# QR factor and sign pivots by panels of 16 columns on VectorE

### What does this kernel compute?

```python
def _L1_cond_ref(x, cond, P, W, b):        # P is 288 x 64
    U, _ = jnp.linalg.qr(P)
    R = _rotation(cond, W, b)              # expm of a skew 64 x 64 matrix
    z = jnp.einsum('btn,nd->btd', x, U)
    z_rot = jnp.einsum('btd,bde->bte', z, R)
    return x + jnp.einsum('btd,nd->btn', z_rot - z, U)
...
h = _L0_cond_ref(x, ...)   # attention, then 4 experts
h = _L1_cond_ref(h, ...)
h = _L2_cond_ref(h, ...)
h = _L3_cond_ref(h, ...)
```

### Which lines change?

The matrix is worked on in four panels of 16 columns. Both halves of 128 partitions and the spread panel (16 rows of 16 entries on every partition, and the partition's own row behind them) lie in one PSUM bank, so that a step inside a panel needs VectorE alone: a reciprocal, the weights, a product of up to 16x15 entries and its subtraction; a pivot step has one instruction more. Between panels TensorE transposes what is done, VectorE keeps it, TensorE makes the next panel and spreads it. Two of the QR's panels are in L0's attention and what precedes it, the other two in expert 0, and the pivots follow behind them. The products that nobody reads leave the beats; those around the transposes behind L0's attention write another bank. The row maxima run less far ahead of the beats. Some loads of small tables move.

```diff
+PB = 16
+PANELS = D // PB
+D_AT, OWN_AT, PRODUCT_AT = 0, PB * PB, PB * PB + PB
+FIXES = 4
+STEP_SLOTS = 0.56
...
-DENSE_FROM = 46
...
-    places = [("pre", 1), ("pre", 2)] + [("start", i) for i in range(4)] + [("bounce", 0)] * 4 + [("max", 2 * i + 1) for i in range(7)]
-    left = D - 1 - len(places)
-    places += [("beat", 0, 53 * i // left) for i in range(left)]
+    def steps(what, k, first, *places):
+        for i, place in enumerate(places):
+            put(place, "step", what, k, first + i)
+
+    def hand_on(what, k, turned, updated, spread):
+        put(turned, "turn_panel", what, k)
+        put(turned, "keep_rows", what, k)
+        put(updated, "update", what, k)
+        put(updated, "mask", what, k + 1)
+        put(spread, "spread", what, k + 1)
+
+    def beat(b):
+        return "beat", 0, b
+
     put(("pre", 0), "gram", 0)
-    for j, place in enumerate(places):
-        put(place, "step", j)
-    for i, beat in enumerate(FIX_AT):
-        put(("beat", 0, beat), "fix", i)
+    put(("pre", 0), "mask", "qr", 0)
+    put(("pre", 0), "spread", "qr", 0)
+    steps("qr", 0, 0, *[("pre", 0)] * 2, *[("start", i) for i in range(4)], *[("bounce", 0)] * 6, *[beat(b) for b in (16, 20, 24, 28)])
+    hand_on("qr", 0, beat(32), beat(35), beat(38))
+    steps("qr", 1, 0, *[beat(41 + 22 * i // PB) for i in range(PB)])
+    hand_on("qr", 1, beat(63), ("tail", 0), ("tail", 1))
 
     hidden_places = []
     for e in range(E):
         hidden_places += [("fc1", e, m) for m in range(MH)]
-        hidden_places += [("fc2", e, t, k) for t in range(TB) for k in range(3)] if e < E - 1 else [("fc2", e, 0, 0)]
-    chain = [("pivot", j) for j in range(D)] + [("turn", k) for k in range(TURNS)]
-    for i, item in enumerate(chain):
-        put(hidden_places[(i + 1) * len(hidden_places) // len(chain) - 1], *item)
+        hidden_places += [("fc2", e, t, k) for t in range(TB if e < E - 1 else 2) for k in range(3)]
+    hidden_places.pop()
+    at = [0.0]
+
+    def later(slots):
+        place = hidden_places[int(at[0])]
+        at[0] += slots
+        return place
+
+    steps("qr", 2, 0, *[later(STEP_SLOTS) for _ in range(PB)])
+    at[0] = int(at[0]) + 1
+    hand_on("qr", 2, later(1), later(1), later(0))
+    steps("qr", 3, 0, *[later(STEP_SLOTS) for _ in range(PB)])
+    for i in range(FIXES):
+        at[0] = int(at[0]) + 1
+        put(later(0), "fix", i + 1)
+    put(later(1), "mask", "lu", 0)
+    put(later(0), "spread", "lu", 0)
+    for k in range(PANELS):
+        steps("lu", k, 0, *[later(STEP_SLOTS) for _ in range(PB)])
+        if k < PANELS - 1:
+            at[0] = int(at[0]) + 1
+            hand_on("lu", k, later(1), later(1), later(0))
+    for k in range(TURNS):
+        put(later(1), "turn", k)
...
-    ahead, lead = per - 1, per + per // 2
+    ahead, lead = per - 1, per + per // 4
     if beat < 0:
         return ahead
-    return min(per * NG, ahead + 1 + beat + min(3 * (beat + 1) // 4, lead - ahead))
+    return min(per * NG, ahead + 1 + beat + min((beat + 1) // 2, lead - ahead))
...
-            def product_for_nobody(beat):
-
-                bank = open_bank(pe, ("nobody", beat), 4 + beat % 2)
-                half = N // 2
-                mmul(bank[:, 0:half], kT[:, 1, 0, 0:P], kT[:, 1, 1, 0:half], start=True, stop=True).then_inc(*bank_filled(("nobody", beat)))
-                mmul(bank[:, half:N], kT[:, 1, 0, 0:P], kT[:, 1, 1, half:N], start=True, stop=True).then_inc(*read("nobody", beat))
...
-                if l == 0:
-                    mmul(bank, kT[:, 0, 0, 0:P], kT[:, 0, 1, :], start=True, stop=True)
...
             def gram_product(i):
 
-                bank = open_bank(pe, ("gram", i), HH_BANK)
-                pe.wait_ge(*(on("columns_orthogonal") if i else on("columns_loaded")))
+                bank = open_bank(pe, ("gram", 1) if i else ("qr",), HH_BANK)
+                if i:
+                    pe.wait_ge(*on("columns_orthogonal"))
+                    for c in range(NC3):
+                        done = mmul(bank[0:D, 0:D], v_c[:, c, :], v_c[:, c, :], start=(c == 0), stop=(c == NC3 - 1))
+                    done.then_inc(*bank_filled(("gram", 1)))
+                    return
+                pe.wait_ge(*on("first_constants_loaded"))
+                mmul(bank[0:D, PRODUCT_AT:PRODUCT_AT + D], eye[0:D, 0:D], eye[0:D, 0:D], start=True, stop=True)
+                pe.wait_ge(*on("columns_loaded"))
                 for c in range(NC3):
-                    done = mmul(bank[0:D, 0:D], v_c[:, c, :], v_c[:, c, :], start=(c == 0), stop=(c == NC3 - 1))
-                done.then_inc(*bank_filled(("gram", i)))
-
-            def schur_row(j):
-
-                bank = open_bank(pe, ("HH", j), HH_BANK)
-                if j == 0:
-                    pe.wait_ge(*on("first_constants_loaded"))
-                    pe.wait_ge(*on("schur_constants_loaded"))
-                pe.wait_ge(*on("schur_reduced", j - 1))
-                mmul(bank[0:D, 0:D + 1], eye[0:D, j:j + 1].to_broadcast([D, D]), schur[:, j:j + D + 1], start=True,
-                     stop=True).then_inc(*bank_filled(("HH", j)))
+                    done = mmul(bank[D:P, PRODUCT_AT:PRODUCT_AT + D], v_c[:, c, :], v_c[:, c, :], start=(c == 0), stop=(c == NC3 - 1))
+                done.then_inc(*bank_filled(("qr",)))
+
+            def spread(what, k):
+
+                if (what, k) == ("qr", 0):
+                    pe.wait_ge(*on("one_set"))
+                pe.wait_ge(*on("panel_masked", (what, k)))
+                if what == "qr":
+                    done = mmul(factor[:, D_AT:OWN_AT], one[D:P, :].to_broadcast([D, P]), masked[D:P, :], start=True, stop=True)
+                else:
+                    for half in (slice(0, D), slice(D, P)):
+                        done = mmul(factor[half, D_AT:OWN_AT], one[half, :].to_broadcast([D, D]), masked[half, :], start=True, stop=True)
+                done.then_inc(*sig("panel_spread", (what, k)))
+
+            def turn_panel(what, k):
+
+                pe.wait_ge(*on("panel_done", (what, k)))
+                columns = slice(0, (k + 1) * PB)
+                if what == "qr":
+                    nc.tensor.transpose(factor[columns, 0:D], inverted[D:P, columns], eye[D:P, D:P])
+                    done = nc.tensor.transpose(factor[columns, D:3 * D], scaled[:, columns], eye)
+                else:
+                    done = nc.tensor.transpose(factor[columns, 0:P], scaled[:, columns], eye)
+                done.then_inc(*sig("panel_turned", (what, k)))
+
+            def update(what, k):
+
+                pe.wait_ge(*on("panel_rows_kept", (what, k)))
+                rows, columns = slice(0, (k + 1) * PB), slice((k + 1) * PB, (k + 2) * PB)
+                own = factor[:, OWN_AT:OWN_AT + PB]
+                if what == "qr":
+                    mmul(own, eye, unreduced[:, columns], start=True, stop=False)
+                    done = mmul(own, rows_kept[rows, D:3 * D], rows_kept[rows, columns], start=False, stop=True)
+                else:
+                    right = slice(D + columns.start, D + columns.stop)
+                    for half, others in ((slice(0, D), right), (slice(D, P), columns)):
+                        mmul(own[half, :], eye[:, half], unreduced[:, columns], start=True, stop=False)
+                        done = mmul(own[half, :], rows_kept[rows, half], rows_kept[rows, others], start=False, stop=True)
+                done.then_inc(*sig("panel_made", (what, k + 1)))
...
-            def pivot_row(j):
-
-                bank = open_bank(pe, ("LU", j), HH_BANK)
-                pe.wait_ge(*on("rows_reduced", j - 1))
-                mmul(bank[0:D, j:D], eye[0:D, j:j + 1].to_broadcast([D, D]), W[:, j:D], start=True, stop=True).then_inc(*bank_filled(("LU", j)))
...
-                    if l == 0 and beat >= DENSE_FROM:
-                        product_for_nobody(beat)
...
-                products_for_nobody(("before", l, "T2"), 8)
+                products_for_nobody(("before", l, "T2"), 8, HH_BANK if l else 4)
...
             def gram_kept(i):
-                bank = filled(dve, "gram", 0)
-                v.tensor_copy(schur[:, 0:D], bank[0:D, 0:D]).then_inc(*read("gram", 0))
-                wait_read(dve, "gram", 0)
-                dve.sem_inc(*sig("schur_reduced", -1))
-
-            def step(j):
-
-                bank = filled(dve, "HH", j)
-                if j == 0:
-                    dve.wait_ge(*on("schur_constants_loaded"))
-                weights, window = bank[0:D, 2 * D:3 * D], schur[:, j + 1:j + 1 + D]
-                lin_step(v.reciprocal(hh[:, 0:1], bank[0:D, 0:1]))
-                lin_step(v.scalar_tensor_tensor(out=weights, in0=hh[:, 0:1].to_broadcast([D, D]), scalar=limit[:, j:j + 1],
-                                                in1=bank[0:D, 1:D + 1], op0=ALU.max if j % 2 else ALU.min, op1=ALU.mult))
```

(146 more changed lines are left out.)

61 lines of the change are left out of this document (28 added, 33 removed).

### Where does the old version spend its time?

How to read it: one execution, slowest core, us unless ns; L and a number is a source line. 1 busy time by engine, 2 the same in 40 slices (tenths; PEclk the granted TensorE clock), 3 DMA queues, 4 the chain that set the end, 5 groups by cost and what they waited for, 6 DMA issues and landing times.

```text
span 688.0 us, 9379 instructions; the slowest of 8 cores (672.4 to 688.0 us)
## 1 busy us (share of the span) xinstructions
PE 575.9 (84%) x3208; PEld 392.8 (57%) x3208; DVE 394.2 (57%) x1091; ACT 271.3 (39%) x431; POOL 181.5 (26%) x175
## 2 busy tenths in 40 slices
PE   4768489889998999899998895378999998667887
PEld 2445243445665677687776774254444687454467
DVE  5578556664435555767658647569661534557431
ACT  6401134333425434606326222204686370415733
POOL 2400033200013352634616314001331161203513
PEclk9968869998999999999999999579999999969999
DMA  7670851100312020331702300456220430452100
GB/s 186 163 199 7 163 121 43 48 24 23 110 33 88 0 79 1 98 118 35 217 1 72 95 12 8 125 169 133 71 62 19 124 95 12 127 149 62 44 1 19
DMA packets 28749, 54.28 MB, mean 79 GB/s; under 512 B 3578, under 2 KB 15262, under 8 KB 28702
## 3 DMA queue, kind: packets, MB, share of 16 engines
q1 hardware_dynamic: 27676, 51.97, 28.1%
q10 hardware_dynamic: 1026, 1.71, 0.9%
HBM read 45.47 MB, written 7.37 MB: 77 GB/s over the span
## 4 chain that ended last, share of the span: by engine, by line
PE 51%; DVE 25%; DMA 8%; ACT 7%; issue 6%; SPq 2%; DVEq 1%; POOL 0%; ACTq 0%
PE ps L591 6%; DVE mx L1501 4%; PE ps L571 4%; PE ps L478 4%; PE ps L538 3%; PE ps L479 3%; PE ps L480 3%; PE ps L622 3%; PE ps L850 3%; PE ps L852 2%; PE ps L851 2%; PE ps L564 2%; DMA qT<-xhat 2%; DMA kT<-parts 2%; DMA stage<-in_L_w 2%
## 5 line engine op out<-in xcount | busy, mean ns | idle before, releaser
L1501 DVE TENSOR_REDUCE mx<-ps 128x1 f32<-128x512 f32 x160 | 103.8, 686 | 50.2 <-PE ps L538 42.0
L1334 ACT ACTIVATE pT<-ps 128x512 f32<-128x512 f32 x160 | 90.4, 597 | 104.2 <-PE ps L571 98.9
L1159 POOL TENSOR_TENSOR w_l<-stage,w_h 128x1152 fp32r<-128x1152 f32 (+1 forms) x21 | 49.9, 2380 | 201.5 <-ACT w_h L1277 201.5
L1165 POOL TENSOR_TENSOR hid_l<-hid,hid_h 128x512 fp32r<-128x512 f32 (+1 forms) x54 | 66.6, 1234 | 111.7 <-ACT hid_h L1372 111.0
L538 PE MATMUL ps<-kT,qT 128*128 128x512 f32 x160 | 69.6, 467 | 24.6 <-DMA kT<-parts 22.2
L571 PE MATMUL ps<-qT,kT 128*128 128x512 f32 (+1 forms) x192 | 67.3, 392 | 5.2 <-DMA qT<-xhat 4.3
L850 PE MATMUL ps<-w_h,hid_h 128*128 128x288 f32 x198 | 64.0, 323 | 2.2 <-DVE w_l L1472 2.2
L1370 ACT ACTIVATE hid<-ps,b 128x512 f32<-128x512 f32 (+1 forms) x54 | 35.1, 649 | 71.7 <-PE ps L482 71.7
L852 PE MATMUL ps<-w_h,hid_l 128*128 128x288 f32 x198 | 59.4, 300 | 0.0
L851 PE MATMUL ps<-w_l,hid_h 128*128 128x288 f32 x198 | 59.4, 300 | 0.0
L591 PE MATMUL ps<-pT,vals 128*32 128x512 f32 (+1 forms) x384 | 56.4, 562 | 1.9 <-ACT pT L1334 1.5
(11 more groups left out here) (256 smaller groups left out, 1062.6 us busy)
## 6 DMA issues: line engine op xcount, KB each, us to landing
stage<-in_L_w SPq DMA_DIRECT2D x24, 576.0 KB, 4.4
mod_columns<-in_mod_columns SPq DMA_DIRECT2D x6, 864.0 KB, 8.3
kT<-parts SPq DMA_DIRECT2D x12, 288.0 KB
stage<-in_L_w_qkv SPq DMA_DIRECT2D x6, 432.0 KB, 3.6
stage<-in_L_w SPq DMA_DIRECT2D x6, 432.0 KB, 4.8
qT<-parts SPq DMA_DIRECT2D x8, 288.0 KB
stage<-in_w_skew SPq DMA_DIRECT2D x6, 384.0 KB, 4.0
mod_gate<-in_mod_gate SPq DMA_DIRECT2D x6, 324.0 KB, 10.1
```

The costliest lines, as they stand in the source:

```text
L1165: gp.tensor_tensor(hid_l[:, m, 0:n], hid[m % 3][:, 0:n], hid_h[:, m, 0:n].bitcast(F32), ALU.subtract).then_inc(*sig("hidden_low", (l, e, m)))
L1334: run(pT[:, step % 2, j * N:(j + 1) * N], bank, ACT.Exp, scale=SCALE).then_inc(*read(l, "S", beat))
L1501: v.tensor_reduce(mx[g % 2][:, t * G + j:t * G + j + 1], bank, AX_X, ALU.max).then_inc(*read(l, "M", k))
```

### How long did it take before?

| what | value |
|---|---|
| median of 3 runs | 689.46 us (687.35 to 690.84) |
| the profiled execution, its own time | 689.79 us |
| its span, slowest core (core 1) | 688.0 us |
| spans of the 8 cores | 672.4 to 688.0 us |
| TensorE busy | 575.9 us (84%) |
| VectorE busy | 394.2 us (57%), 1091 instructions |
| ScalarE busy | 271.3 us (39%) |
| GpSimd busy | 181.5 us (26%) |
| chain that ended last: TensorE, VectorE, DMA, ScalarE | 51%, 25%, 8%, 7% |

### What was expected?

The prediction took TensorE to set the pace in L0's beats and VectorE to become the limit in the experts. It summed 689 - 32 (beats) + 18 (experts) to 675 us, range 659 to 690.

### Did it help?

Slower: a run takes 4.9% more time than it did.

| what | before | after |
|---|---|---|
| median | 688.47 us (687.35 to 690.84, 4 runs) | 722.83 us (722.5 to 724.42, 4 runs) |
| ratio, 95% interval | | 1.0493 (1.0454 to 1.0532) |
| span of the slowest core | 688.0 us (core 1) | 720.7 us (core 5) |

A forecast was written before the change was run, and what follows sets the result against it.

The forecast's parts named there:

- TensorE limits L0's beats, which give back 32 us: L0's beats: TensorE sets the pace, 96 of 106 us busy, VectorE is no limit at 60; 32 us come off.
- the 35 us that the forecast added up: L0's beats: filler about 13 us plus 4 for pairs, row products about 9, their waits for VectorE 9.
- The fear that the clock falls in the beats without filler: L0's beats: TensorE's clock falls, half the gain goes, experts grow by 25 us, giving 698 us; slower had chance 0.12.
- A pivot step costs 1.25 us on VectorE against 1.4 before: Experts: two instructions of 0.26 us, three near 0.2 us, with gaps 1.25 us; the pivots save some 8 us.
- VectorE's total of 175 us against a stage of 155 us, so the stage grows by 18: Experts: 100 us busy, some 35 us waits and gaps, about 40 us added; TensorE under 140 us, VectorE becomes the limit.

### Why was the prediction wrong: a forecast of 675 us, 722.8 us measured?

The forecast was that L0's attention gives back 32 us, since TensorE loses its filler (products that nobody reads) and the small products that spread a row, and that the experts grow by 18 us, since VectorE gets more to do than the stage is long. The main cause of the slower kernel is the second of these, two and a half times as large: the experts grew from 202.6 to 249.8 us (medians over the cores), because the work that VectorE took over lengthens them nearly one for one. On core 1 its busy time in the first three experts grew by 54.0 us and they by 49.6 us. With 34 us of VectorE's work left out of the pivot steps the experts came down to 218.0 us and the kernel from 722.8 to 687.8 us. TensorE's clock in experts 1 and 2 rose with it (core 1, 0.80 to 0.87 and 0.79 to 0.93), so a part of this may have come through the clock. A second cause, missing from the forecast, is the shorter lead of the row maxima: with it undone the kernel took 694.4 us.

- **TensorE limits L0's beats, which give back 32 us: right in size, wrong in its account.** The 64 beats, from their first exponential to their last, became 32.2 us shorter and the stage 35.1 us; it would have been 45.6 us with the long lead. But 17 of the 35 us that the forecast added up for it were put down to the filler. Taken alone out of the kernel before, its removal saved nothing: the kernel went from 691.1 to 698.0 us, as the clock on core 1 fell from 0.91 to 0.80 in the beats. Put back ahead of the scores in the changed kernel with the long lead, it cost 7.7 us, and L0's attention was still 37.7 us shorter than in the kernel before. So most of the gain comes from the row-by-row steps going, and the filler's price depends on them. That the sum came out at 32 us is luck: too much for the filler, too little for the steps, and 10.5 us lost to the short lead. How the steps' part divides between TensorE's small products and VectorE's fewer instructions was not tried.
- **The fear that the clock falls in the beats without filler** came true in part, and for another reason. In the changed kernel it is 0.85 where it was 0.94 (medians of the cores, the last 58 beats). With the long lead put back and still no filler it is 0.95, and these beats take 68.3 us instead of 78.4. So it was the short lead that lowered it, and the gain of the stage stayed even so.
- **A pivot step costs 1.25 us on VectorE against 1.4 before: nearly right.** The two large instructions were put at 0.26 us and measured 0.245 and 0.256; the five sum to 1.11 us, plus about 0.2 us of gaps, so 1.3 us.
- **VectorE's total of 175 us against a stage of 155 us, so the stage grows by 18: this is the step that failed.** The sum let the new work use up VectorE's idle time: 20 us of the 155 were free in it, and the waits for TensorE's row products went away. VectorE's work did come, but its idle time hardly shrank. In the first three experts of core 1 it was 51.8 us of 139.9 and is 47.4 us of 189.5. In experts 1 and 2 of core 1 the waits for row products made way for more short gaps between small instructions (334 instead of 149, 13.3 us instead of 7.0) and for other waits, most of them for TensorE. Why the idle time stays so nearly the same is argued, not shown: VectorE and TensorE both keep the order of the program, so a place where VectorE stands idle isn't filled with work that stands elsewhere.
- **Where it fell.** The pivots were 19, 19, 19 and 7 per expert and are 0, 29, 31 and 5 now, as the QR steps stand ahead of them. On core 1 experts 1 and 2 got 23.0 and 20.5 us more VectorE work and became 22.6 and 21.2 us longer. Whether an even spread would have cost less was not tried, and the runs leave little room for it: with 34 us of the pivots' work left out, expert 1 still had 9.3 us more work than before and was 7.3 us longer. Only expert 0 had some room: it got 10.5 us more and became 5.8 us longer, and with the QR steps' weights, products and subtractions left out VectorE lost 21 us there and the expert only 9.
- **L2 and L3 were not in the sum at all.** How far the row maxima run ahead, and the beat of their transposes (from the tenth to the twelfth of sixteen, a line of the change that the cut diff leaves out), hold for all layers. The shorter lead cost 8.0 us in L2's attention and 12.2 in L3's; put alone into the kernel before, it made the two 18.9 us longer and the kernel 714.2 us instead of 691.1. In L3 TensorE waited 6.4 us for VectorE's division of the previous group ahead of the maxima's transposes. The kernel before and the changed one with the long lead have no such wait, and the kernel before with the short lead alone has it, at 6.2 us.

By stage medians -35.1 + 47.2 + 8.0 + 12.2 - 0.5 = +31.8 us, against +34.4 us measured for the kernel. Of the forecast's miss of 47.8 us the experts are 29 and L2 and L3 are 20.

### What carries over to other kernels?

When work moves onto an engine that runs in order, don't count its idle time as room: here 54 us more work left 47 of 52 idle us as they were. Where the engine's order is as tight as here, take first that each us of work added is a us more, and let a run with a part of the work left out say how much room there is. Read every changed constant for all the places that use it; here a shorter lead cost 20 us in two layers that the change otherwise leaves alone, and 10 us more in L0. A filler that holds the clock up and the small dependent steps that make it needed should be judged together: neither half of the change tells what the other is worth.

### What did the runs show of the hardware?

- Removing 89 matmuls in L0's beats, most of them of 512 columns, left TensorE busy for only 5.4 us less in the same 106 us (96.2 to 90.8), since the rest ran at a lower clock (0.91 to 0.80). The Trainium skill, "TensorE: Matmul & The Clock Gate", section "HAM oscillation — how this bites in real kernels", tells of kernels whose waits between groups of products send TensorE back to the low clock; this pair of runs agrees in kind.
- The same beats without filler and without row-by-row steps held 0.95 with the long lead of the maxima and 0.85 with the short one (medians of the cores).
- VectorE's subtraction of the rounded weights (128x576, both inputs in SBUF) has a mean of 1,120 ns after (791 ns before, on core 1), where single ones take 0.76 us. On core 5:

```profile
238.59 1.71 DVE L1541 TENSOR_TENSOR w_l<-stage,w_h 128x576 fp32r<-128x576 f32 x1
...
254.06 0.76 DVE L1541 TENSOR_TENSOR w_l<-stage,w_h 128x576 fp32r<-128x576 f32 x1
```

```profile
238.29 1.38 POOL L1229 TENSOR_TENSOR hid_l<-hid,hid_h 128x512 fp32r<-128x512 f32 x1 [1.40 <-ACT hid_h L1441]
...
248.43 1.35 POOL L1229 TENSOR_TENSOR hid_l<-hid,hid_h 128x512 fp32r<-128x512 f32 x1 [0.36 <-ACT hid_h L1441]
258.98 1.27 POOL L1229 TENSOR_TENSOR hid_l<-hid,hid_h 128x512 fp32r<-128x512 f32 x1 [9.20 <-ACT hid_h L1441]
```

The one of 1.71 us began while GpSimd's instruction ran, and that of 0.76 us in a stretch in which GpSimd had none. The Trainium skill, "SBUF — State Buffer", section "Who interferes with whom", says that a VectorE instruction with two SBUF inputs contends with a GpSimd instruction that reads SBUF; this trace agrees.
